# A fused two-layer convolution net without padding rows between its images

### Which function is being tuned?

```python
x: (32, 16, 256, 256) float32

def _L0_conv_ref(x, conv_w, w1, b1, w2, b2):
    y = conv3x3_same(x, conv_w)
    h = relu(einsum('bchw,kc->bkhw', y, w1) + b1)      # 128 hidden channels
    return x + einsum('bkhw,ck->bchw', h, w2) + b2

def _L1_conv_ref(x, w1, b1, w2, b2):
    out = relu(conv3x3_same(x, w1) + b1)
    return conv3x3_same(out, w2) + b2 + x
```

### What does the change do?

The image pitch becomes 256 rows, so there are 128 blocks and each block belongs to one image. The host pads every image by itself in the input that conv0 reads. Where conv1 or conv2 crosses the edge of an image, TensorE uses a third (conv1) or a third and fourth (conv2) copy of the weights in which the taps across the edge are zero. The mask tables, their two loads, and POOL's bias add go; VectorE adds the bias and the residual in one instruction. c1 lies one row behind the block, so a last half block of c1 is computed in a round of the drain: one more turn of x1 by DMA, a conv1 of 24 matmuls, a ReLU, a half copy on POOL, and a turn of c1 by DMA ahead of the last conv2.

```diff
-PITCH = H + 2
 PER_STRIPE = IMAGES // SIDE // STRIPES
 ROWS = 8
 DUOS = 4
-BLOCKS = PER_STRIPE * PITCH // ROWS
+IMAGE = H // ROWS
+BLOCKS = PER_STRIPE * IMAGE
 TAPS = (1, 0, 2)
 HIDS = 8 * BLOCKS
 HID_RING = 5
 X1_RING = 3
 LAG = 4
-NEVER = -3.0e38
-assert PER_STRIPE * PITCH % ROWS == 0
...
-        conv1 = sbuf("conv1", [P, 2, 3, QUAD])
-        conv2 = sbuf("conv2", [P, 2, 3, QUAD])
+
+        conv1 = sbuf("conv1", [P, 3, 3, QUAD])
+        conv2 = sbuf("conv2", [P, 4, 3, QUAD])
...
-        x1_keep = sbuf("x1_keep", [P, 2 * BLOCKS])
-        x1_bias_at = sbuf("x1_bias_at", [P, 2 * BLOCKS])
-        c1_bias_at = sbuf("c1_bias_at", [P, 2 * BLOCKS])
...
-        LOADS = 10
+        LOADS = 8
...
+            def turn_odd_of_last(before, to, done):
+                sp.dma_start(to[odd_duos, 0:2, :], before[odd_duos, 2:4, :]).then_inc(done, 16)
...
+                if n - 2 == BLOCKS:
+                    sp.wait_ge(conv1_done, 2 * BLOCKS)
+                    turn_odd_of_last(x1_sb[(n - 3) % X1_RING], x1_turned, x1_copied)
...
                 if exists(n - 3):
                     sp.wait_ge(out_ready, 2 * (n - 3) + 1)
                     store(n - 3, 0)
+                if n - 2 == BLOCKS:
+                    sp.wait_ge(c1_even, n - 1)
+                    turn_odd_of_last(c1_sb[(n + 1) % 2], c1_turned, c1_copied)
                 if exists(n - 2):
                     sp.wait_ge(c1_even, n - 1)
                     turn_odd(zero if n == 2 else c1_sb[(n + 1) % 2], c1_sb[n % 2], c1_turned, c1_copied)
...
-            for dst, src in ((mix1_raw, mix1_w), (mix1_bias, mix1_b), (mix2, mix2_w), (x1_keep, x1_mask),
-                             (x1_bias, x1_b), (conv1, conv1_w), (c1_bias, c1_b), (c1_bias_at, c1_mask),
-                             (conv2, conv2_w), (out_bias, out_b)):
+            for dst, src in ((mix1_raw, mix1_w), (mix1_bias, mix1_b), (mix2, mix2_w), (x1_bias, x1_b),
+                             (conv1, conv1_w), (c1_bias, c1_b), (conv2, conv2_w), (out_bias, out_b)):
...
                 if exists(n - 2):
                     pool.wait_ge(x1_ready, 4 * (n - 2) + 4)
                     nc.gpsimd.tensor_copy(x1_turned[:], x1_sb[(n - 2) % X1_RING][:]).then_inc(x1_even, 1)
-                if exists(n):
-                    pool.wait_ge(xr_loaded[n % 2], 16 * (n // 2) + 16)
-                    for k in range(2):
-                        nc.gpsimd.tensor_scalar(xr_sb[n % 2][:, k::2, :], xr_sb[n % 2][:, k::2, :],
-                                                x1_bias_at[:, 2 * n + k:2 * n + k + 1], None, ALU.add
-                                                ).then_inc(xb_ready, 1)
                 if exists(n - 2):
                     pool.wait_ge(c1_ready, 2 * (n - 2) + 2)
                     nc.gpsimd.tensor_copy(c1_turned[:], c1_sb[n % 2][:]).then_inc(c1_even, 1)
-
-            pool.wait_ge(tables_ready, 2)
+                if n - 2 == BLOCKS:
+                    pool.wait_ge(c1_ready, 2 * BLOCKS + 1)
+                    nc.gpsimd.tensor_copy(c1_turned[:, 0:2, :], c1_sb[n % 2][:, 0:2, :]).then_inc(c1_even, 1)
...
             def conv1_(n, k, pair):
 
+                even = 2 if k == 0 and n % IMAGE == 0 else 1
+                duos = ((x1_turned, even), (x1_sb[n % X1_RING], 0))
                 for step in range(3):
                     for q in range(2):
-                        for d, tile in enumerate((x1_turned, x1_sb[n % X1_RING])):
+                        for d, (tile, at) in enumerate(duos if n < BLOCKS else duos[:1]):
                             for u in range(2):
-                                last = conv(bank(pair, u, 2 * q + (d ^ q)), conv1[:, 1 - d], tile, 2 * k + q,
+                                last = conv(bank(pair, u, 2 * q + (d ^ q)), conv1[:, at], tile, 2 * k + q,
                                             slice(HALF * u, HALF * (u + 1)), step)
                 last.then_inc(conv1_done, 1)
 
             def conv2_(n, k, pair):
 
+                first, last = k == 0 and n % IMAGE == 0, k == 1 and n % IMAGE == IMAGE - 1
+                duos = ((c1_sb[n % 2], k, 2 if first else 0), (c1_turned, 1 - k, 3 if last else 1))
                 for step in range(3):
                     for u in range(2):
-                        for d, (tile, at) in enumerate(((c1_sb[n % 2], k), (c1_turned, 1 - k))):
+                        for d, (tile, slot, at) in enumerate(duos):
                             for q in range(2):
-                                last = conv(bank(pair, q, 2 * u + (d ^ u)), conv2[:, d], tile, 2 * at + u,
+                                last = conv(bank(pair, q, 2 * u + (d ^ u)), conv2[:, at], tile, 2 * slot + u,
                                             slice(HALF * q, HALF * (q + 1)), step)
                 last.then_inc(conv2_done, 1)
...
                     before_segment(n, 4)
-                    if exists(n - 3):
-                        pe.wait_ge(c1_copied, TURN * (n - 2))
+                    pe.wait_ge(c1_copied, TURN * (n - 2) if exists(n - 3) else TURN * BLOCKS + 16)
                     conv2_(n - 4, 1, seg_pair(4))
...
                     before_segment(n, 6)
                     pe.wait_ge(x1_copied, TURN * (n - 1))
+                    conv1_(n - 2, 0, seg_pair(6))
+                if n - 2 == BLOCKS:
+                    before_segment(n, 6)
+                    pe.wait_ge(x1_copied, TURN * BLOCKS + 16)
                     conv1_(n - 2, 0, seg_pair(6))
...
                 nc.scalar.activation(c1_sb[n % 2][:, 2 * k:2 * k + 2, :], banks[:, 2 * pair:2 * pair + 2, :], ACT.Relu,
-                                     bias=c1_bias_at[:, bass.ds(2 * n + k, 1)]).then_inc(c1_ready, 1)
+                                     bias=c1_bias[:, 0:1]).then_inc(c1_ready, 1)
...
                 dve.wait_ge(upd_done, STRIPES * n + j + 1)
-                dve.wait_ge(xb_ready, 2 * n + k + 1)
+                dve.wait_ge(xr_loaded[n % 2], 16 * (n // 2) + 16)
                 nc.vector.scalar_tensor_tensor(x1_sb[n % X1_RING][:, 2 * k + q, :], banks[:, 2 * pair + k, :],
-                                               x1_keep[:, bass.ds(2 * n + k, 1)], xr_sb[n % 2][:, j, :],
-                                               ALU.mult, ALU.add).then_inc(x1_ready, 1)
+                                               x1_bias[:, 0:1], xr_sb[n % 2][:, j, :],
+                                               ALU.add, ALU.add).then_inc(x1_ready, 1)
 
...
-            nc.vector.tensor_scalar(x1_bias_at[:], x1_keep[:], x1_bias[:, 0:1], None, ALU.mult
-                                    ).then_inc(tables_ready, 1)
-            nc.vector.tensor_scalar(c1_bias_at[:], c1_bias_at[:], c1_bias[:, 0:1], None, ALU.add
-                                    ).then_inc(tables_ready, 1)
...
+def without(m, *taps):
+    m = m.reshape(4, CH, 3, 2, CH).copy()
+    for ri, ro in taps:
+        m[ri, :, :, ro, :] = 0.0
+    return m.reshape(HALF, 3, QUAD)
+
+
+def halves(*pieces):
+
+    lower = np.stack([np.roll(m, QUAD * turned, 0) for m, turned in pieces], 1)
+    upper = np.stack([np.roll(m, QUAD * (1 - turned), 0) for m, turned in pieces], 1)
+    return np.concatenate((lower, upper))
...
+    m1, m2 = around(d1), around(d2)
+    conv1 = halves((m1, 0), (m1, 1), (without(m1, (2, 0), (1, 1)), 1))
+    conv2 = halves((m2, 0), (m2, 1), (without(m2, (0, 0)), 0), (without(m2, (3, 1)), 1))
```

More of the change, by code:

```diff
@@ L23 @@
 LAG = 4
-NEVER = -3.0e38
-assert PER_STRIPE * PITCH % ROWS == 0
+assert H % ROWS == 0
 def exists(n):
@@ L45, in seg_pair, with build_program @@
     return (1 - i) % 4
-def build_program(nc, xs, xr, conv0_w, conv1_w, conv2_w, mix1_w, mix2_w, mix1_b, x1_b, c1_b, out_b,
-                  x1_mask, c1_mask, out):
+def build_program(nc, xs, xr, conv0_w, conv1_w, conv2_w, mix1_w, mix2_w, mix1_b, x1_b, c1_b, out_b, out):
     f32, f32r = mybir.dt.float32, mybir.dt.float32r
@@ L100, in build_program @@
         mix1_split = sem("mix1_split")
-        tables_ready = sem("tables_ready")
         conv0_done = sem("conv0_done")
@@ L110, in build_program @@
         upd_done = sem("upd_done")
-        xb_ready = sem("xb_ready")
         x1_ready = sem("x1_ready")
@@ L290, in emptied @@
                     pe.wait_ge(x1_ready, 4 * (n - 1) + 2)
-                if i == 6 and exists(n - 2):
+                if i == 6 and n - 2 in range(BLOCKS + 1):
                     pe.wait_ge(c1_ready, 2 * (n - 2) + 1)
@@ L413, in step @@
                 relu_hidden(n, 5)
-                if exists(n - 2):
+                if n - 2 in range(BLOCKS + 1):
                     relu_c1(n - 2, 0, seg_pair(6))
@@ L422, in _ @@
             act.wait_ge(weights_loaded, 16 * LOADS)
-            act.wait_ge(tables_ready, 2)
             rounds(step)
@@ L491, in _ @@
                                     ).then_inc(mix1_split, 1)
-            dve.wait_ge(tables_ready, 2)
             rounds(step)
@@ L530 @@
         L1_conv_w1, L1_conv_b1, L1_conv_w2, L1_conv_b2))
-    tall = np.zeros((STRIPES, 1 + PER_STRIPE * PITCH + 1, CH, SIDE, W), f)
```

(19 more changed lines are left out.)

### What did one profiled run look like?

The page is one execution under the profiler, slowest core; times in us unless marked ns, Lnnn a source line. Parts: engine busy times, 40 slices in busy tenths (PEclk is TensorE's granted clock), DMA queues, the critical chain, the costliest instruction groups (busy, mean ns, idle before and its releaser), DMA issues.

```text
span 3787.4 us, 117061 instructions
## 1 busy us (share of the span) xinstructions
PE 3738.7 (99%) x53664; PEld 1173.5 (31%) x53664; DVE 2282.3 (60%) x2068; ACT 1888.8 (50%) x1807; POOL 1221.5 (32%) x521
## 2 busy tenths in 40 slices
PE   6999999999999999999999999999999999999998
PEld 2333333333333333333333333333333333333332
DVE  4666666665666566666666666665666566666664
ACT  3555545554455455445554545554454555445553
POOL 2323333332333233333323333332333233233321
PEclk8999999999999999999999999999999999999999
DMA  6677677667777776777677677767767766777773
GB/s 189 203 226 221 218 214 233 219 211 219 225 222 211 228 220 214 217 228 224 209 222 224 217 214 233 220 210 223 222 220 212 231 218 212 218 227 223 210 223 127
DMA packets 169254, 819.84 MB, mean 216 GB/s; under 512 B 36032, under 2 KB 36672, under 8 KB 102720
## 3 DMA queue, kind: packets, MB, share of 16 engines
q1 hardware_dynamic: 168768, 812.35, 69.4%
HBM read 406.41 MB, written 135.27 MB: 143 GB/s over the span
## 4 chain that ended last, share of the span: by engine, by line
PE 98%; issue 1%; DMA 0%; DVE 0%; SPq 0%; ACT 0%; POOLq 0%; POOL 0%
PE banks L231 56%; PE banks L270 24%; PE banks L323 18%; DMA x_sb<-xs 0%; DVE y_low L438 0%; DMA yb<-y_low 0%; ACT hid L383 0%; SPq L192 0%; ACT ya L388 0%; SPq L155 0%; DVE hid L433 0%; DMA c_turned<-c_sb 0%; POOLq L52 0%; SPq L156 0%; POOL x_turned L209 0%
## 5 line engine op out<-in xcount | busy, mean ns | idle before, releaser
L383 ACT ACTIVATE hid<-banks,mix_bias 128x1024 f32<-128x1024 f32 x1032 | 1150.3, 1115 | 1151.7 <-PE banks L323 1151.7
L433 DVE TENSOR_SCALAR hid<-banks,mix_bias 128x1024 f32<-128x1024 f32 x1032 | 1317.9, 1277 | 482.4 <-PE banks L323 482.3
L231 PE MATMUL banks<-x_sb,conv 64*32 64x510 f32 (+1 forms) x18576 | 1445.4, 594 | 7.9 <-DMA x_sb<-xs 7.9
L270 PE MATMUL banks<-hid,mix 128*32 128x512 f32 x8256 | 942.5, 597 | 0.8 <-DVE hid L433 0.8
L213 POOL TENSOR_SCALAR xr_sb<-xr_sb,x_bias_at 128x1024 f32<-128x1024 f32 x258 | 731.1, 2847 | 458.7 <-DMA xr_sb<-xr 458.7
L218 POOL COPY c_turned<-c_sb 128x2048 f32<-128x2048 f32 x129 | 243.9, 1890 | 1806.0 <-ACT c_sb L397 1806.0
L231 PE MATMUL banks<-c_sb,conv 64*32 64x510 f32 (+1 forms) x6192 | 721.3, 594 | 9.0 <-DMA c_turned<-c_sb 9.0
L231 PE MATMUL banks<-c_turned,conv 64*32 64x510 f32 (+1 forms) x6192 | 721.3, 594 | 0.0
L231 PE MATMUL banks<-x_turned,conv 64*32 64x510 f32 (+1 forms) x6192 | 718.9, 592 | 0.0
L438 DVE TENSOR_TENSOR y_low<-banks,ya 128x1024 fp32r<-128x1024 f32 x258 | 315.9, 1225 | 457.9 <-ACT ya L388 457.9
L447 DVE SCALAR_TENSOR_TENSOR x_sb<-banks,x_keep,xr_sb 128x512 f32<-128x512 f32 x516 | 387.3, 751 | 333.9 <-PE banks L270 325.5
(11 more groups left out here) (17 smaller groups left out, 1008.8 us busy)
## 6 DMA issues: line engine op xcount, KB each, us to landing
x_sb<-xs SPq DMA_DIRECT2D x258, 1024.0 KB, 8.8
xr_sb<-xr SPq DMA_DIRECT2D x129, 1024.0 KB, 5.3
out<-out_sb SPq DMA_DIRECT2D x258, 512.0 KB, 5.2
ya<-y_low SPq DMA_DIRECT2D x516, 128.0 KB, 3.9
yb<-y_low SPq DMA_DIRECT2D x516, 128.0 KB, 4.2
x_turned<-x_sb SPq DMA_DIRECT2D x257, 256.0 KB, 3.9
c_turned<-c_sb SPq DMA_DIRECT2D x257, 256.0 KB, 2.4
x_turned<-out_sb SPq DMA_DIRECT2D x1, 256.0 KB, 3.6
```

What stands on the lines that cost most here:

```text
L231: return nc.tensor.matmul(to[:, :, w], weights[rows, tap, :], src[:, :, r], start=(step == 0), stop=(step == 2))
L270: last = nc.tensor.matmul(bank(pair, j % 2, c), mix2[:, row, :], hid[(8 * n + 2 * j + row) % HID_RING][:, c, :], start=(row == 0), stop=(r ...
L383: nc.scalar.activation(hid[m % HID_RING][:, 0:2, :], banks[:, 2 * pair:2 * pair + 2, :], ACT.Relu, bias=mix1_bias[:, 0:1]).then_inc(relu_a ...
L433: nc.vector.tensor_scalar(hid[m % HID_RING][:, 2:4, :], banks[:, 2 * pair:2 * pair + 2, :], mix1_bias[:, 0:1], 0.0, ALU.add, ALU.max).then ...
```

### How long did it take before?

| what | value |
|---|---|
| median of 3 runs | 3790.96 us (3790.89 to 3791.9) |
| profiled execution, its own time | 3789.17 us |
| span of its profile | 3787.4 us |
| mean granted TensorE clock | 0.995 of full speed |
| TensorE (PE) busy | 3738.7 us, 99% of the span |
| VectorE (DVE) busy | 2282.3 us, 60% |
| ScalarE (ACT) busy | 1888.8 us, 50% |
| GpSimd (POOL) busy | 1221.5 us, 32% |
| the chain that ended last | PE 98% of the span |

### Did it help?

Run time went down by 0.52%.

The changed kernel takes 3770.27 us, the median of 5 runs (3769.72 to 3772.73), against 3790.89 us for the kernel before (5 runs, 3787.86 to 3791.9). The ratio is 0.9948 with a 95% interval of 0.9934 to 0.9963, so it is faster by 20.6 us or 0.5%. The profiled execution took 3770.27 us at a span of 3768.5 us and a mean granted clock of 0.994.

The account below looks back on a forecast made before the run. The prediction took TensorE to bound the kernel: 3790.96 us, less 28.88 for one round and 0.95 at the start, plus 6.9 in the drain, gives 3768.0 us, 0.6% faster, with a range of 3763 to 3775 us.

Parts of the forecast that it names:

- TensorE bounds the kernel, so the masks and POOL's bias add lie off the path: Steady stretch: TensorE busy 292.00 of 292 us, other engines have idle time; removing masks and bias add gives nothing by itself.
- A round is worth 28.88 us: Steady part: updates recurring twice per round put a round at 28.88 us, and one of 129 rounds goes.
- The edge weights cost nothing: TensorE's convolutions: the edge weights change no matmul's shape or number.
- Two loads less at the start save 0.95 us: Start: two loads issued ahead of the second input go, issues follow at 0.47 us, so 0.95 us goes.
- The drain gets longer by 6.9 us: Drain: half a conv1 between the conv2 segments and a wait before the last conv2 add 6.9 us.
- a sum of 4.7 us: Drain, wait before last conv2: output add 1.28 us, two DMA issues about 0.5 us each, landing 2.40 us.
- the estimated 2.2: Drain: 24 matmuls of conv1, estimated at 2.2 us from the conv2 segments' rate and three dependent steps.
- The strongest way to end slower, a turned tile late in every round: Steady rounds: colliding copies or DMAs cost 0.3 us in each of 128 rounds, giving 3806 us; slower by over 0.2%: 0.02.

### Why was the prediction right?

It said 3768.0 us (3763 to 3775), 0.6% faster; the kernel took 3770.27 us, 0.5% faster. **The cause is one round of TensorE's work less, 28.87 us in the traces, of which a longer drain gives 9.77 us back.** Nothing else in the change moved the time by an amount that the runs can tell from zero, which is to within about 4 us for the masks and POOL's add.

- *TensorE bounds the kernel, so the masks and POOL's bias add lie off the path.* Right. With the masks, their loads and POOL's add taken out alone and 129 blocks kept, the time was 3789.48 us against 3789.66 us, while POOL's busy time fell from 1221.5 to 490.8 us. In the middle of the kernel TensorE is busy for 292.00 of 292 us with or without them.
- *A round is worth 28.88 us.* Right. With 128 blocks in the kernel before, and all its masks, the time fell by 28.6 us (3763.21 for 3791.77), and its last steady update started 28.90 us earlier. In the changed kernel the last steady update starts 28.87 us earlier. The edge weights cost nothing: a conv segment is 48 matmuls in 2.73 us in both.
- *Two loads less at the start save 0.95 us.* Wrong. The issue of the second input came 0.94 us earlier (5.43 for 6.37 us), but its landing took 7.58 us for 6.87, so the first conv0 segment that needs it started 0.22 us earlier, and by 61.6 us the lead was 0.02 us. The prediction counted issues, and the transfer of the input took the gain back: the 16 DMA engines are at over nine tenths for much of these microseconds in both traces.
- *The drain gets longer by 6.9 us, by half a conv1 and by a wait for the output add, two issues and the landing of turned c1.* The mechanism was right and the size off: 9.77 us between the traces. With the half block of conv1 and its turns left out of the changed kernel, the time was 3760.71 us, ratio 0.9924 for 0.9948, or 9.1 us less. The wait measured 4.63 us for a sum of 4.7 us, partly by luck: the store's issue took 0.34 us for 0.5, and the turn 2.77 us from the start of its issue to its landing, for 0.5 + 2.40 us. The half conv1 took 2.7 us for the estimated 2.2. The rest, 2.5 us, is the clock, for which the sum had no term: it left the three conv2 segments at their 9.51 us (3.2 us each, the mean of a stretch that ran partly at the low clock), and they took 4.78, 2.73 and 4.49 us, 12.0 us in all. Of that, 1.8 us is the last conv2, which now follows 4.7 us without matmuls. It began at a granted clock of 0.50, the lower of TensorE's two levels, with matmuls of 1.06 us for 0.59 us. The new wait costs its length and then slows what follows it. The other 0.7 us is not the change's: the first conv2 began at 0.50 behind a wait of over 6 us in both kernels, and took 4.08 us in the one trace and 4.78 us in the other. The same three segments, back to back, took 9.51, 10.23, 10.24 and 10.60 us in the four kernels that have no half block.
- That the wait causes the slow last conv2 was tested by filling it with matmuls: the granted clock over the last conv2 was 1.00 for 0.63, and it took 2.88 us for 4.49 us. (The kernel as a whole stayed at 3770.21 us for 3770.27. In its trace the turn landed 1.1 us later behind the start of its issue, which takes back most of the gain; why it did is open.) With the turn issued ahead of the store, the wait was 2.2 us, and the last conv2 took 2.87 us at a granted clock of 1.00.
- *The strongest way to end slower, a turned tile late in every round.* It did not happen. The wait for turned c1 occurs three times in the whole kernel, 13.6 us in sum, and turned x1 is waited for once, 0.4 us; all of it lies in the drain.

The missing 0.95 us and the extra 2.9 us of drain make the forecast gain too large by 3.8 us. The spans bear that out (18.9 us for 22.9, with 0.2 us elsewhere in the drain, a net figure: one conv segment there took 0.85 us more at a lower clock, and the rest less). The medians differ by 20.6 us, 1.7 us more than the spans, because the profiled execution of the kernel before, with 3789.17 us, was faster than its median. The two misses of the sum point the same way and do not hide each other.

The Trainium skill, "TensorE: Matmul & The Clock Gate", section "The HAM clock gate", says that the array runs at 1.2 GHz after idling and at 2.4 GHz once activity has lasted. The traces agree: the granted clock is 0.50 after waits of 4.7 and 6.2 us and 1.00 in unbroken work, and the two lengths of a matmul there, 1.06 and 0.59 us, stand in the ratio of 1.8. They also show the clock fall behind two waits of 1.3 and 1.2 us, as told below, so a long idle time is not the only thing that lowers it. The same page, "Packing small matmuls", says that matmuls on different tiles of the array overlap, so that a pack spans hardly more than one of them. That agrees with the half conv1, whose 24 matmuls took the time of 48.

### What carries over to other kernels?

When one engine is busy for the whole steady part, count that engine's passes: a round less is worth its full length, and work taken off any other engine is worth nothing until it shortens that count. Price the drain apart, as a chain of waits and not of work, and put every segment behind a wait of several microseconds with the low clock at its start, not at the mean of a stretch: here the clock was 0.50 behind waits of 4.7 and 6.2 us, and 1.00 behind one of 2.2 us. In a single DMA queue, a late transfer that something waits for belongs ahead of a store that nothing waits for: with the last turn of c1 ahead of the store, the wait fell from 4.7 to 2.2 us and the kernel took 3766.7 us (the intervals of the two times overlap).

### What did the runs show of the hardware?

- Half a convolution is no cheaper than a whole one when what is left out are tiles that work side by side: 24 matmuls of the half conv1 took 2.7 us (the 10.21 us piece of the chain in which it lies, less 4.78 us for the conv2 before it and 2.73 us for the conv2 behind it), the same as 48 in every steady segment. Each tile still has its six matmuls one after another, 0.43 us apart. The next conv2 began on the free tiles before the half conv1 ended, at 3751.31 us for 3752.33 us, but half conv1 and conv2 together still took 5.43 us, as long as two whole segments (5.46 us).
- The clock also fell where TensorE had only short waits, and not in every trace alike. Just behind the last steady update TensorE waits twice for ReLUs of the hidden tile, 1.3 and 1.2 us. The waits are the same in all seven traces, but the conv segment that follows took 2.73 us in the kernel before and with the masks out alone, 3.58 us in the changed kernel, 3.64 us without the half block and with the matmuls added, 5.23 us with 128 blocks alone, and 5.21 us with the turn ahead of the store. The chain of waits of the changed kernel, beside windows over the same place (columns as above):

```profile
3698.72 1.12 ACT hid L389
...
3700.77 1.12 ACT hid L389
...
3703.16 3.58 PE banks L230 x48
```

```profile
3700.00:3704.00 4.00, 2.79 (x32) 1.06 (x40) 2.09 (x3) 1.90 (x2) 0.79 (x1) 0.69 0.34 135
```

  The three conv2 segments near the end varied in the same way, from 9.51 to 10.60 us, and so did the start, where the granted clock from 30 to 52 us was 0.79 to 0.89. This may explain much of the scatter of 3 to 7 us between executions of one kernel; nothing was run to show it.
- The same DMA issue, of the last turn of c1, took 0.52 us in one kernel and 1.68 us in another that differed from it only in TensorE's instructions.
